# Grouped attention's output transposes in a key bank, and second experts as pairs on row halves

## What was changed

In the grouped stage the two output transposes of a chunk write key bank 0 (bank 1 of the memory) instead of bank 0. They stand right behind the next chunk's input transposes, and the input transposes no longer wait for the sum into h; the first keys of the chunk after do. The sum into h (finish) moves from the end of VectorE's chunk to behind its second maximum. Mean and variance are left in one tile without two copies.

In the second experts the weights of expert 2q lie on rows 0 to 63 and those of expert 2q + 1 on rows 64 to 127, and x is held on both halves, so one expert of a pair is multiplied on each half, without zeros. All eight gelus of a chunk are kept (hid has room for two chunks), and a tile's eight down products go side by side into one bank, ahead of them a bias product from three bfloat16 parts of b2. VectorE multiplies the whole bank by the shares and sums over nine entries, the ninth being h, which ScalarE puts there. The ups of the next chunk stand between the downs of tiles. The transposes of shares and the bias products by shares are gone. The split of b2 in three parts is done in the first experts' stage. The diff is cut; of the second experts, behind its bank names, only the new lines are shown.

```diff
-             (S.w1_1[0:D, :, :], A["w1_1"].rearrange("e d h -> d e h")), (S.w2_1[:, :, :], A["w2_1"].rearrange("e h d -> h e d")),
-             (S.b1_1[:, :], A["b1_1"].rearrange("e h -> h e")), (S.b2_1[:, :], A["b2_1"])]
+             (S.w1_1[0:D, :, :], A["w1_1"].rearrange("(q a) d h -> a d q h", a=2)[0]),
+             (S.w1_1[D:128, :, :], A["w1_1"].rearrange("(q a) d h -> a d q h", a=2)[1]), (S.w2_1[:, :, :], A["w2_1"].rearrange("e h d -> h e d")),
+             (S.b1_1[:, :], A["b1_1"].rearrange("e h -> h e")), (S.b2_row[:, :], A["b2_1"].rearrange("e d -> (e d)").partition_broadcast(3))]
...
+            def split_b2(eng):
+                split.start(eng)
+                do = split.do
+                do(V.tensor_copy(b2_part[:, 0, :], S.b2_row[:, :]))
+                do(V.tensor_tensor(b2_rest[:, 0, :], S.b2_row[:, :], b2_part[:, 0, :], ALU.subtract))
+                do(V.tensor_copy(b2_part[:, 1, :], b2_rest[:, 0, :]))
+                do(V.tensor_tensor(b2_rest[:, 1, :], b2_rest[:, 0, :], b2_part[:, 1, :], ALU.subtract))
+                do(V.tensor_copy(b2_part[:, 2, :], b2_rest[:, 1, :]))
+                do(V.tensor_scalar(b2_rest[:, 0, :], b2_part[:, 0, :], S.ident[0:3, 0:1], None, ALU.mult))
+                for k in (1, 2):
+                    do(V.scalar_tensor_tensor(b2_rest[:, 0, :], b2_part[:, k, :], S.ident[0:3, k:k + 1], b2_rest[:, 0, :],
+                                              ALU.mult, ALU.add))
+                do(V.tensor_copy(S.b2_3[:, :], b2_rest[:, 0, :]))
...
+            split_b2(dve)
...
                 st.do(V.tensor_tensor(S.h[:, tiles, :], S.h[:, tiles, :],
-                                      S.ps[0][:, 0:CH * D].rearrange("p (k d) -> p k d", d=D), ALU.add))
+                                      key_bank[0][:, 0:CH * D].rearrange("p (k d) -> p k d", d=D), ALU.add))
                 st.mark("added")
-                measure_h(nc, S, st, c, stats_f, mv_f)
+                for k in range(CH):
+                    st.done(V.bn_stats(stats_f[:, k, :], S.h[:, c * CH + k, :]))
+                st.wait()
+                for k in range(CH):
+                    st.done(V.bn_aggr(S.stat[:, c * CH + k, :], stats_f[:, k, :]))
                 st.end()
             def chunk(c, r, before, after):
                 soften(c * 2 + 1, 1)
+                if before:
+                    finish(c - 1)
                 weigh(c * 2 + 1, 1)
                 if has_second(c):
                     add_experts(c + 2)
                     prepare(c + 2)
                 if after:
                     weigh(c * 2 + 2, 0)
-                if before:
-                    finish(c - 1)
...
-            def turn_x(c, r, finished):
+            def turn_x(c):
                 pe.wait_ge(x_made, c + 1)
-                if finished:
-                    fin_st.after(pe, "added", c - 3)
+                if c > 0:
+                    pe.wait_ge(y_copied, 6 * c)
                 for k in range(CH):
...
                 if c > 0 or j > 0:
                     pe.wait_ge(y_copied, 6 * c + 2 * j)
+                if c >= 2 and j == 0:
+                    fin_st.after(pe, "added", c - 2)
...
             def turn_out(c):
                 pe.wait_ge(o_copied, c * 2 + 2)
-                if c < NCH - 1:
-                    pe.wait_ge(y_copied, 6 * min(c + 2, NCH - 1) + 6)
-                else:
-                    fin_st.after(pe, "added", c - 1)
+                pe.wait_ge(y_copied, 6 * min(c + 2, NCH))
                 for p in range(2):
-                    last = nc.tensor.transpose(S.ps[0][:, T * p:T * p + T], oT[:, c % 2, p, :], S.ident[:, :])
+                    last = nc.tensor.transpose(key_bank[0][:, T * p:T * p + T], oT[:, c % 2, p, :], S.ident[:, :])
                 last.then_inc(final, 1)
-            turn_x(0, 0, False)
+            turn_x(0)
             for j in range(3):
                 keys(0, 0, j)
             score(0, 0, 0)
             for c in range(NCH):
                 n, r, after = c * 2, c % 2, c + 1 < NCH
                 score(n + 1, r, 1)
-                if after:
-                    turn_x(c + 1, 1 - r, c >= 2)
                 if c > 0:
                     project(n - 1, 1)
                 if after:
+                    turn_x(c + 1)
+                if c > 0:
+                    turn_out(c - 1)
+                if after:
                     keys(c + 1, 1 - r, 0)
                 mix(n, c, 0)
                 if after:
                 if after:
                     keys(c + 1, 1 - r, 2)
                     score(n + 2, 1 - r, 0)
-                if c > 0:
-                    turn_out(c - 1)
                 mix(n + 1, c, 1)
...
             exponential(0, 0)
             for c in range(NCH):
                 n, r, after = c * 2, c % 2, c + 1 < NCH
+                if c > 0:
+                    copy_out(n - 1, 1)
                 if after:
                     copy_x(c + 1, 1 - r)
                 exponential(n + 1, 1)
-                if c > 0:
-                    copy_out(n - 1, 1)
                 if after:
...
-        hid = sb("hid1", [HID, 4, W])
+        hid = sb("hid1", [HID, 2, E1, W])
+        parts = sb("parts", [128, 2, CH, D, E1 + 1])
         acc = sb("acc", [128, 2, CH, D])
...
+        up_bank = lambda p, a: S.ps[2 * (p % 2) + a]
+        y_bank = lambda k: S.ps[4 + k % 2]
+        x_bank = S.ps[6]
+        score_bank = [S.ps[7], S.ps[6]]
...
+                for k in range(CH):
+                    t = c * CH + k
+                    last = V.tensor_scalar(xr[:, r, k, :, :], bc(S.h[:, t, :].unsqueeze(1), [128, 2, D]), S.stat[:, t, 0:1],
+                                           r2[:, t:t + 1], ALU.subtract, ALU.mult)
+                last.then_inc(x_made, 1)
+            def logit(c):
+                for a in range(2):
+                    V.tensor_tensor(logits[:, :, :].rearrange("p (k a) e -> p a k e", a=2)[:, a],
+                                    score_bank[a][:, 0:2 * E1].rearrange("p (k e) -> p k e", e=E1),
+                                    bc(S.br1[:, :].unsqueeze(1), [128, 2, E1]), ALU.add).then_inc(logits_read, 1)
+            def best():
...
+            def spread():
+                st.done(V.tensor_tensor(hot[:, 1, :, :], hot[:, 1, :, :], hot[:, 0, :, :], ALU.subtract))
...
+            def multiply(c, r, k):
+                dve.wait_ge(y_ready, c * CH + k + 1)
+                V.tensor_tensor(parts[:, r, k, :, 0:E1].rearrange("p d e -> p e d"), y_bank(k).rearrange("p (e d) -> p e d", d=D),
+                                bc(share[:, r, k, :].unsqueeze(2), [128, E1, D]), ALU.mult).then_inc(weighed, 1)
+            def total(c, r, k):
+                if k == 0:
+                    dve.wait_ge(h_put, c + 1)
+                    if c >= 2:
+                        dve.wait_ge(sent[r], 16 * (c // 2))
+                dve.wait_ge(weighed, c * CH + k + 1)
+                V.reduce_sum(acc[:, r, k, :], parts[:, r, k, :, :], AX.X).then_inc(summed, 1)
+            def chunk(c, r, after, second):
+                multiply(c, r, 0)
+                if after:
+                    logit(c + 1)
+                    dve.wait_ge(logits_read, 2 * (c + 2))
+                    best()
+                total(c, r, 0)
+                if second:
+                    normed(c + 2, r, True)
+                multiply(c, r, 1)
+                if after:
+                    st.wait()
+                    where()
+                total(c, r, 1)
+                if after:
+                    st.wait()
+                    mark_best()
+                    st.wait()
+                    mark_hot()
+                multiply(c, r, 2)
+                if after:
+                    st.wait()
+                    spread()
+                    gate(c + 1)
+                total(c, r, 2)
+                if after:
+                    st.wait()
+                    weigh()
+                multiply(c, r, 3)
+                if after:
+                    st.wait()
+                    shares(1 - r)
+                total(c, r, 3)
+                if after:
+                    st.wait()
+            st.do(V.tensor_scalar(r2[:, :], S.stat[:, :, 1], 1.0 + EPS, EPS * EPS, ALU.mult, ALU.add))
+            st.do(V.reciprocal(r2[:, :], r2[:, :]))
...
+                pe.wait_ge(x_made, c + 1)
+                if c > 0:
+                    pe.wait_ge(x_copied, c)
+                    pe.wait_ge(logits_read, 2 * c)
+                for k in range(CH):
+                    last = nc.tensor.transpose(x_bank[:, T * k:T * k + T], xr[:, r, k, :, :].rearrange("p a d -> p (a d)"),
+                                               S.ident[:, :])
+            def router(c, r):
+                if c > 0:
+                    pe.wait_ge(logits_read, 2 * c)
+                for k in range(0, CH, 2):
+                    for a in range(2):
+                        rows = slice(D * a, D * a + D)
```

(195 more changed lines are left out.)

78 lines of the change are left out of this document (35 added, 43 removed).

## The computation

```python
h = h + _L1_attn_ref(_layernorm(h, axis=-1), L1_attn_Wq, L1_attn_Wk, L1_attn_Wo)   # 10 heads, groups of 32 tokens
h = h + _L1_ffn_ref(_layernorm(h, axis=-1), gamma, beta, Wr, br, W1, b1, W2, b2)
# _L1_ffn_ref: normalise once more, scale by gamma and beta;
# a router picks the 2 best of 8 experts for each token and softmaxes the two scores;
# expert e is gelu(x @ W1[e] + b1[e]) @ W2[e] + b2[e], 64 -> 128 -> 64, all in float32
```

## Baseline

| what | value |
|---|---|
| median of three runs | 887.86 us |
| the profiled execution's span | 885.2 us |
| TensorE products busy | 552.8 us, 62% |
| VectorE busy | 502.5 us, 57% |
| ScalarE busy | 231.2 us, 26% |
| granted TensorE clock, 600 to 650 us | 0.73 |
| granted TensorE clock, 780 to 870 us | 1.00 |
| TensorE busy, 780 to 870 us | all of it |

### Profiler output for the unedited kernel

The page is one execution under the profiler, slowest core; times in us unless marked ns, Lnnn a source line. Parts: engine busy times, 40 slices in busy tenths (PEclk is TensorE's granted clock), DMA queues, the critical chain, the costliest instruction groups (busy, mean ns, idle before and its releaser), DMA issues. The chain is left out here.

```text
span 885.2 us, 12279 instructions
## 1 busy us (share of the span) xinstructions
PE 552.8 (62%) x4080; PEld 402.8 (46%) x4080; DVE 502.5 (57%) x1726; ACT 231.2 (26%) x386; POOL 263.3 (30%) x371
## 2 busy tenths in 40 slices
PE   0786899600069847327007996243766756999998
PEld 0465456300057635026007996022434444777776
DVE  5786222389936669873004553154878753665564
ACT  0221121490011111001002432121543432443343
POOL 1111000186634210077753442636552000000000
PEclk9999999855578955555557998556887866999999
DMA  4160000000000063000003553101100000000000
GB/s 149 36 222 0 1 1 1 0 0 0 0 1 1 1 115 78 2 24 26 26 19 78 115 121 74 19 13 22 20 16 11 1 1 0 7 8 12 7 7 12
DMA packets 57413, 27.61 MB, mean 31 GB/s; under 512 B 47591, under 2 KB 54471, under 8 KB 56583
## 3 DMA queue, kind: packets, MB, share of 16 engines
q1 hardware_dynamic: 36360, 18.45, 8.4%
q10 hardware_dynamic: 16896, 4.20, 2.1%
q0 software_dynamic: 4096, 4.20, 1.9%
HBM read 15.29 MB, written 11.54 MB: 30 GB/s over the span
## 5 line engine op out<-in xcount | busy, mean ns | idle before, releaser
L1978 DVE SCALAR_TENSOR_TENSOR acc<-banks,share,acc 128x64 f32<-128x64 f32 x256 | 55.0, 277 | 47.0 <-PE banks L2062 44.9
L1305 POOL DMA_INDIRECT slot_x<-xn,slot_u x64 | 63.8, 997 | 41.1 <-DVE before L1255 21.9
L2062 PEld LDWEIGHTS banks<-w,hid 128*128 128x128 f32 x512 | 65.3, 192 | 23.1 <-issue 22.5
L1701 POOL DMA_INDIRECT yg<-slot_y,slot_u x64 | 62.1, 970 | 30.0 <-issue 18.2
L2053 PE MATMUL banks<-x4T,w 128*128 128x512 f32 x128 | 69.1, 635 | 0.0
L2062 PE MATMUL banks<-w,hid 128*128 128x64 f32 x512 | 63.1, 269 | 0.0
L2114 ACT ACTIVATE hid<-banks,b 128x512 f32<-128x512 f32 x64 | 43.8, 686 | 72.7 <-PE banks L2053 72.7
L1031 PE MATMUL banks<-ident,qk_rows 128*128 128x128 f32 x64 | 10.1, 310 | 76.5 <-POOL qk_rows L1003 76.5
L1429 PE MATMUL banks<-ident,xs 128*64 128x128 f32 x128 | 18.3, 289 | 48.3 <-DVE xsT L1514 48.2
L1527 POOL COPY w1e<-w 65x128 f32 x128 | 31.3, 290 | 52.8 <-PE banks L1438 39.5
L641 DVE TENSOR_TENSOR proj<-banks,proj_b 128x1300 f32<-128x1300 f32 x8 | 12.1, 1511 | 57.5 <-PE banks L689 57.5
(11 more groups left out here) (368 smaller groups left out, 1324.1 us busy)
## 6 DMA issues: line engine op xcount, KB each, us to landing
slot_x<-zeros SPq DMA_DIRECT2D x4, 1024.0 KB, 8.2
xs<-slot_x SPq DMA_DIRECT2D x32, 128.0 KB, 2.3
slot_y<-ys ACTq DMA_DIRECT2D x32, 128.0 KB, 2.0
x_bc<-in_x SPq DMA_DIRECT2D x1, 2048.0 KB
w<-in_w SPq DMA_DIRECT2D x1, 2048.0 KB
idx_bc<-idx_scratch SPq DMA_DIRECT2D x1, 1024.0 KB, 4.7
slot_x<-xn,slot_u POOLq DMA_INDIRECT x64, 2.1
yg<-slot_y,slot_u POOLq DMA_INDIRECT x64, 2.5
```

Of the source, the lines that this page charges most:

```text
L1305: nc.gpsimd.indirect_dma_start(A["slot_x"], bass.IndirectOffsetOnAxis(ap=S.slot_u[:, c, b:b + 1], axis=0), S.xn[:, b, :], None).then_inc(s ...
L1701: nc.gpsimd.indirect_dma_start(yg[:, j, b, :], None, A["slot_y"], bass.IndirectOffsetOnAxis(ap=S.slot_u[:, j, b:b + 1], axis=0)).then_inc( ...
L1978: add_st.done(V.scalar_tensor_tensor(acc[:, r, k, :], S.ps[4 + e % 4][:, D * k:D * k + D], share[:, r, k, e:e + 1], acc[:, r, k, :], ALU.m ...
L2062: last = M(S.ps[4 + e % 4][:, D * k:D * k + D], hid[:, e % 4, T * k:T * k + T], S.w2_1[:, e, :], start=True, stop=True)
```

## Timing with the edit

New time over old: 0.9704, so faster.

The changed kernel takes 861.48 us (median of 5 runs, 861.19 to 874.95), the kernel before 889.0 us in the same series. The ratio is 0.9704, with a 95% interval of 0.9684 to 0.9723, some 27 us faster; it is taken over fast executions, which leaves out the one of 874.95 us. The profiled execution shown here is one of 874.95 us; what separates the two groups is part of what follows.

The account below looks back on a forecast made before the run. The prediction took waits between TensorE and VectorE to limit the grouped stage and TensorE the second experts. It summed 888 - 9 (grouped) - 30 (experts) + 5 (activation wait) = 854 us and predicted 855 us, range 843 to 869.

Parts of the forecast that it names:

- the size of the experts' chunk: Second experts: paired up products on two row halves run side by side, saving 3.5 to 4 us a chunk, 30 us over eight.
- the clock: Second experts: TensorE's clock falls to half only if VectorE's multiply and sum chain makes TensorE wait; 895 us, slower given 0.02.
- the wait for the gelus: Second experts: the first down product waits for all eight activations instead of one, +5 us less the ups already done.
- The grouped stage: Grouped attention: input transposes lose a 3.33 us wait, first keys wait instead; 1.3 us a chunk, some 9 us over seven.
- two ups of the old form: Second experts: four passes of the old ups take 2.2 us, against at most 1.2 us side by side at full clock.
- The bias product: Second experts: a new product on TensorE, included in the 3.5 to 4 us a chunk without its own size.
- the downs stay: Second experts: the down products stay as they were, with no gain or cost counted for them.
- its case for the other side: Second experts: paired ups don't overlap and VectorE's chain makes TensorE wait, halving its clock; 895 us, slower given 0.02.
- VectorE's product: Second experts: four products and four sums a chunk, about 0.8 us each; with routing some 10 us, under TensorE's 13 us.
- The bias split in the first experts' stage: First experts' stage: splitting the bias there costs up to 3 us, named as a point against the change.

## Review

### Why the prediction of 855 us held, and where its steps did not

The forecast was 855 us, from 843 to 869, and the change measured 861.5 us against 889.0 us before (887.9 us when it was made). Sign and range were right, but two of its steps missed, the size of the experts' chunk and the clock, and the wait for the gelus came out smaller than its term. Some luck is in it: of nine executions of the change, three took 875 us, outside the range.

**The main cause** of the gain is the side-by-side work of two half-row up products in the second experts, and beside it the grouped stage's shorter chunk. The grouped part alone took the kernel from 887.9 to 877.6 us. The ups on two row halves take 1.06 us a pair; with every up product put back on all 128 rows a pair took 1.87 us and the kernel 883.0 us, so 32 pairs are worth 26 us by the sum and 21.6 us by the times. At the full clock a chunk took 17.1 us before, 17.0 us with the ups on all rows and 14.3 us in the change, so the rest of the experts' rebuilding (a new bias product, shares and biases without transpositions) brings nothing of its own: that kernel of full rows still holds the grouped part's change and is 5.4 us slower than the grouped part alone.

**The grouped stage: right.** Forecast: 9 us, because the input transposes lose a wait of 3.33 us but the first keys now wait for the same sum into h. Measured: 10.2 us alone, a chunk of 15.4 us instead of 16.9 us, and that wait of the keys, 0.6 or 1.8 us long, in the trace.

**The experts' chunk at the full clock: the mechanism right, the size too large.** The term that was mis-sized is the 3.5 to 4 us a chunk, 30 us over eight; the measured one is 17.1 - 14.3 = 2.8 us, 23 us. From the timeline of before, an up between downs, and sixteen down records in a row:

```profile
747.58 1.08 PE L2053 MATMUL banks<-x4T,w 128*128 128x512 f32 x2
...
748.49 1.00 PE L2062 MATMUL banks<-w,hid 128*128 128x64 f32 x8
...
749.33 0.60 PE L2041 MATMUL banks<-ident,share 128*8 128x128 f32 x4
...
778.79 1.90 PE L2062 MATMUL banks<-w,hid 128*128 128x64 f32 x16
...
780.62 1.10 PE L2047 MATMUL banks<-b,shareT 8*128 8x64 f32 x8
```

Three entries make up the miss.

- The forecast took two ups of the old form as 2.2 us, from the busy time of the group, which counts the modelled ends. From start to start, an up took 0.91 us before (747.58 to 748.49 us). So a pair saves 1.82 - 1.06 = 0.76 us, 3.0 us a chunk and not 4.
- The bias product, 0.31 us a tile, costs 1.2 us a chunk. It was named and given no price of its own. The transposition of the shares (0.43 us a chunk, start to start) and the bias products by shares (1.03 us) that it replaces gave back hardly more.
- The forecast said that the downs stay. Summed over one whole chunk of each trace they take 6.95 us before and 7.86 us now, 0.9 us more. Eight down products took 1.68 us before as two groups of four behind an up each, 1.83 us where all eight stood in a row (778.79 to 780.62 us), 1.84 us in the new order with the ups on all 128 rows, and take 1.93 us beside half-row ups. So most of it comes with the new order, eight downs without an up between them, and 0.09 us a tile with the half-row neighbours; why, no run shows. Without the bias product, each down beginning its own sum, they were no shorter, measured at the lower level.

Against these the router's products, now on the two row halves too, take 0.5 us less a chunk than before (0.98 to 0.45 us), which the forecast did not name.

The Trainium skill ("TensorEngine Tiling (Array Packing)", Theoretical Speedup) puts two row tiles at up to twice the speed. This case's rows agree and stay under it: 3.71 us one behind the other on the same 64 rows to 2.01 us side by side at the lower level, 1.87 us on all 128 rows to 1.06 us at the full one, so 1.85 and 1.76 times.

**The clock: missed.** The forecast let the clock fall only in its case for the other side, by way of VectorE making TensorE wait; it gave 895 us for that without a working. That way did not occur: VectorE's product took 1.07 us and its sum 0.75 us, where 0.8 us each was said, and TensorE had no wait for it. Yet both profiles of the change have TensorE busy without a break at the lower level for 41 us, from 2 to 3 us ahead of the first downs on, and a chunk takes 26.1 us there instead of 14.3 us. The stretch costs 41 x (1 - 14.3 / 26.1) = 18.5 us; before, the full clock was there as the first downs began. The wait that stood ahead of it was in the forecast, but priced only by its own length: TensorE was idle for 2.12 us for a gelu at a granted clock of 1.00, and in all five profiles with that wait at the full level (two of the change, the new experts alone, the kernel without the bias product, the one with all rows) the level fell within some 1 us of the wait's end. It is this stretch that made the new experts, with the grouped stage as before, worth 3 us (885.0 us). Together with the grouped part they take 16 us off (877.6 to 861.5 us) in the quick executions, and again only 3 us in those of 875 us, which have the stretch.

Four runs show that it is the clock, and what TensorE did while it stayed low or came back. With both products of a pair on the same 64 rows the clock stayed at 0.50 to the end and the kernel took 998.5 us; the same instructions on all 128 rows had it back in 13 us and took 883.0 us. With eight extra full-row products at the stage's start, three of them in the place of that wait, the experts alone went from 885.0 to 872.4 us and the change from its two groups (861 to 866 and 875 us) to 858.1 us (856.1 to 863.7): more work and less time, and in the profile of each no lower level from the first up product to the last chunk. Whether the five products ahead of the stage or the three in the wait do it was not separated. "TensorE: Matmul & The Clock Gate" of the Trainium skill (Part 1, What's actually happening) says that the default state is throttled and activity releases the throttle. By that, a busy engine comes back to the full level; in the runs here it did not do so by being busy alone: a TensorE shown busy 41.00 of 41 us stayed at half, one busy for 243 us on end in the kernel of 998.5 us did too, and the same stream came back when its ups were on all 128 rows. In the change it came back after those 41 us with half-row ups too.

**The waiting for eight gelus: there, but smaller than the 5 us.** The forecast had the first down product wait for all eight gelus, +5 us less the ups already done, and put the whole 5 us into its sum. From the first copy of the stage's transposed input (x4T) to the first down it is 13.4 us (728.5 to 741.9 us), 7.1 us before (739.6 to 746.7 us): 6.3 us more. But the ups of that chunk are done by then, and the last chunk has only downs. Taken over the whole stage, what is left beside eight chunks at the full clock and the price of the stretch is 144.7 - 8 x 14.3 - 18.5 = 11.8 us, against 145.6 - 8 x 17.1 = 8.8 us before: as an estimate, 3 us. The bias split in the first experts' stage was given up to 3 us and left out of the sum. From the first transposition there to the last it is 74.1 us (466.9 to 541.0 us), 73.0 us before (467.6 to 540.6 us), so 1.1 us in this pair of profiles, less than the executions of one kernel differ by.

**What stays open.** No profile caught an execution near 861 us. The mean clock of one (861.2 us) is 0.773 for a span of 859.5 us, against 0.759 for 873.2 us, so as an estimate it has 2 x (873.2 x 0.241 - 859.5 x 0.227) = 31 us less of the lower level; at the chunk times above that is 31 x 0.452 = 14 us, and 13.7 us is what separates the spans. That fits, and where those 31 us lie was not seen. Why the stretch ends after 41 us in one execution and sooner in another was not tried, nor why half-row ups keep the lower level for so long.

### What to carry to other kernels

Price a product by the distance from one start to the next and not by busy time over count, and give every added instruction on the limiting engine its own term, however small. When full-row products become half-row ones, ask what the clock will do: read the granted clock of the stage's start, and count the stage's work at the lower level too, since here a stretch of 41 us took back 18 us of a gain of 23. A wait can cost more than its length: here the clock fell near its end, so look at the granted clock on both sides of it. A few products on all rows, put into such idle time, can be worth more than they cost: here 12.6 us for the new experts alone.

### What the runs showed of the hardware that was not expected

- A TensorE that is busy all the time can stay at half clock: 41.00 of 41 us busy at 0.50 in the change, and 243 of 243 us, from 747 us of the span on, in the kernel whose pairs share 64 rows (998.5 us). With 128 rows in the same places the clock was 1.00 from 755 us on.
- In five profiles the clock fell from 1.00 to 0.50 within some 1 us of the end of an idle time of 2.12 us. That the idle time makes it fall was not tried by itself.
- Once at 1.00, the mixed stream of half-row ups and full downs held it for 105 us (busy 104.50 us). Begun at 0.50, the same stream stayed there for 41 us.
- Taking the bias product out, 0.31 us a tile, gave 850.8 us in one execution and 924 to 936 us in three.
- Two half-row products of 512 columns side by side take 1.06 us at the full clock and 2.01 us at half; one behind the other on 64 rows 3.71 us at half, and on 128 rows 1.87 us at full.
